# Graph network of four layers: register load and window turn behind the rest gathers, scatter ahead of z, nine terms innermost

## The chip, the cores and the metric

The kernel runs on one core of one Trainium2 chip. The metric is the device time of one execution in microseconds (us). The engines are PE (TensorE matmuls; PEld is its loading of weights), DVE (VectorE), ACT (ScalarE), POOL (GpSimd) and SP (SyncE, which issues transfers here). Each engine runs its own instruction stream in order; semaphores tie the streams together.

## The reference

Four graph layers follow each other on 3125 nodes of 16 features and 103125 edges sorted by destination. Each normalizes x, takes the positive part as h, and adds the layer's result to x:

```python
# first layer: 3 rounds, hidden width 9
e_in = concatenate([X[edge_dst], X[edge_src]])          # per edge
msgs = mlp3(e_in, fe...)                                # 32 -> 9 -> 9 -> 9
m = segment_sum(msgs, edge_dst)
X = mlp3(concatenate([X, m]), fx...)
# second layer: weights from 4 edge features, mean, root, batch norm
msg = einsum('ei,eio->eo', v[src], (e @ enet_w.T + enet_b).reshape(-1, 16, 16))
# third layer: weights from 8 edge features (eight terms and a bias: nine)
transformed = einsum('eij,ej->ei', (ef @ kernel + bias).reshape(-1, 16, 16), nf[pair[:, 1]])
aggregated = segment_sum(transformed, pair[:, 0])
# fourth layer: outer product of two node rows
messages = einsum('eu,ev,uvw->ew', x[row], x[col], W_tp)
```

## The kernel before

Edges are padded to 816 tiles of 128, in 102 groups of 8 tiles (NG). Every layer is a loop over groups in which each engine runs its own list of stages; `skewed` (L296) writes it out: at step s a stage with lag n works on group s - n, and stages stand on the engine's queue in the order of the list. Four steps make one turn of a hardware loop. Groups come in pairs (b = 0 and b = 1, even and odd); the destinations of a pair lie in one window of 128 nodes. Nearly all buffers are doubled by b.

First layer, windowed path, `message_round` (L989 on PE): the first linear map is done per node (tables A for destinations and B for sources), so that an edge's input is a row of A plus a row of B. Rows of A come out of the window: on PE `window_turns` (L792, even groups only) loads the window's start into a register (`start_of`, L331), turns that piece of the table by a matmul (L801) into `bank[0]`, ScalarE copies it to `win` (`window_copies`, L1218), and `window_gathers` (L805) multiplies one-hots with it (L822, 16 matmuls a group). Rows of B come in three ways: 3 or 2 tiles by indirect transfers that GpSimd issues (`fetches`, L604, which wait for `gs` of two groups before), 4 tiles by `rest_gathers` (L752, 16 matmuls at L765), and 1 or 2 more by `b_tile` (L748) inside `window_gathers`, behind its waits. VectorE selects and adds to `gs` (`rest_select9`, `both_sides`). PE then turns the input (L936), ScalarE applies relu into `tT`, PE multiplies with the second matrix (z, `z_of` L950, matmul L955), ScalarE makes `parts` of it (`z_parts`), VectorE the low part, and `window_scatters` (L827) adds the group to its window's sums (a lead at L790, eight matmuls at L840). VectorE adds finished windows to the sums (`window_sum`, which reads the window's start into a register too).

PE's order in a step of that layer before the change: window turn (even s), z of s - 2, scatter of s - 4, rest gathers of s, window gathers of s, input turn of s - 1. ScalarE's: copy of win, z's parts, relu of the turned input, and in round 0 two narrowings of one-hots to 8 bits, which are stored for the later rounds. Round 0 also makes the one-hots themselves on VectorE; rounds 1 and 2 load them.

Third layer: per group PE turns the gathered rows, multiplies by the nine weight blocks (`y_of`, L960), ScalarE copies the bias term to `yw` (`y_bias`, L1186), VectorE multiplies the eight other terms by the edge features into `yw` (L1581, four per group) and reduces over nine (L1584), where `yw` is laid out tile, term, output: the reduce's innermost step is 16 floats. Then come one-hots of 456 columns (L1651), the spreading of the message on GpSimd, and 16 scatter matmuls (L915).

## Time and profile before

| | before |
|---|---|
| median of 3 runs | 3167.8 us (3166.97 to 3184.54) |
| profiled execution | 3167.71 us, span 3165.9 us |
| PE, DVE, ACT, POOL busy | 81%, 75%, 27%, 50% of the span |
| mean granted TensorE clock | 0.889 of full |

The span is what the trace covers, from the first instruction to the last. Busy time counts what an engine executes; register loads, branches and waits are not in it. Rounds 0, 1 and 2 of the first layer take the stretches from about 128 to 620 us, 660 to 1055 us and 1093 to 1500 us, the second layer up to about 1980 us, the third from 2015 to 2670 us, the fourth the rest.

### The profile page before, as it was taken

The page shows a single profiled execution, that of the slowest core. Times are in us where ns is not written, and L with a number is a line of the kernel's source. Part 1 is how long each engine was busy: PE and PEld are TensorE (multiplying, and loading weights), DVE is VectorE, ACT ScalarE, POOL GpSimd, SP SyncE. Part 2 cuts the span into 40 slices and gives each one's busy share as a digit, 9 for nine tenths or more (in the row PEclk, how much of TensorE's full clock was granted, in tenths as well). Part 3 has the DMA queues.
Part 4 walks back from the last instruction along what each step waited for, and adds up shares of the span by engine and source line. Part 5 has one row for each costly group of instructions (what it writes and reads, how often), then busy time and mean ns, then how long its engine had stood idle before and what let it go on. Part 6 is the DMA issues. An engine that isn't in the chain of part 4 may idle for free. (4 is left out here: it accounts for less than half of the span.)

```text
span 3165.9 us, 91124 instructions
## 1 busy us (share of the span) xinstructions
PE 2568.3 (81%) x27610; PEld 2042.0 (64%) x27611; DVE 2383.8 (75%) x6524; ACT 862.9 (27%) x2563; POOL 1577.1 (50%) x1945
## 2 busy tenths in 40 slices
PE   0388888778888688888687777699999997999997
PEld 0376677667777577776576666566666665666666
DVE  3588888745555355655688888699999997999995
ACT  0156565512222122222111111122222222111111
POOL 3266666447777266776588887155555553000000
PEclk7577777769999787999799999699999998999997
DMA  6255555334454244454233332000000000111110
GB/s 78 59 155 151 152 152 152 114 85 119 120 122 120 59 105 104 123 123 109 46 76 74 76 76 63 12 22 20 22 22 21 20 22 16 32 31 31 31 31 6
DMA packets 300020, 233.63 MB, mean 74 GB/s; under 512 B 105740, under 2 KB 286892, under 8 KB 299948
## 3 DMA queue, kind: packets, MB, share of 16 engines
q1 hardware_dynamic: 251860, 225.94, 25.0%
q0 software_dynamic: 35296, 6.22, 4.5%
q10 hardware_dynamic: 12792, 0.55, 0.5%
q8 instruction: 40, 0.66, 0.1%
q14 instruction: 32, 0.26, 0.0%
HBM read 204.42 MB, written 28.11 MB: 73 GB/s over the span
## 5 line engine op out<-in xcount | busy, mean ns | idle before, releaser
L619 POOL DMA_INDIRECT g<-table_b,rows x765 | 767.7, 1004 | 210.1 <-issue 209.7
L915 PE MATMUL bank<-ohm,ohY 128*112 128x456 f16 x3264 | 670.7, 358 | 33.1 <-DVE ohY L1639 30.2
L915 PEld LDWEIGHTS bank<-ohm,ohY 128*112 128x112 f16 x3264 | 415.2, 130 | 244.4 <-DVE ohY L1639 32.5
L596 POOL TENSOR_TENSOR ohY<-parts,q7d 128x896 f16<-128x896 f16 x204 | 344.5, 1709 | 347.9 <-DVE parts L1629 347.9
L1651 DVE TENSOR_SCALAR ohm<-iota_m,m4s 128x456 f16<-128x456 f16 x1632 | 426.0, 348 | 18.9 <-PE bank L915 14.9
L765 PE MATMUL bank<-tabB,ohY 128*128 128x126 f16 x4896 | 421.8, 247 | 6.5 <-DVE ohY L1506 4.8
L765 PEld LDWEIGHTS bank<-tabB,ohY 128*128 128x128 f16 x4896 | 359.3, 108 | 45.2 <-issue 21.2
L619 POOL DMA_INDIRECT ohm<-table_h,rows x306 | 320.0, 1046 | 77.7 <-issue 77.7
L781 PE MATMUL bank<-tabH,ohY 128*128 128x224 f16 x2040 | 224.1, 267 | 113.4 <-DVE ohY L1506 104.5
L1529 DVE TENSOR_REDUCE g<-bank 128x36 f32<-128x504 f32 x306 | 206.6, 675 | 137.5 <-PE bank L765 136.4
L822 PE MATMUL bank<-win,ohX 128*128 128x9 f16 (+1 forms) x8160 | 285.0, 169 | 0.0
L781 PEld LDWEIGHTS bank<-tabH,ohY 128*128 128x128 f16 x2040 | 194.3, 101 | 131.5 <-issue 114.4
L822 PEld LDWEIGHTS bank<-win,ohX 128*128 128x128 fp8e4 (+1 forms) x8160 | 259.1, 97 | 3.1
L1160 ACT ACTIVATE tT<-bank,sc 72x128 f32<-72x128 f32 x306 | 110.9, 362 | 543.8 <-PE bank L936 530.6
L973 PE MATMUL bank<-bd_y,tT 128*128 128x288 f32 x816 | 230.3, 426 | 3.1 <-ACT tT L1148 3.0
L955 PE MATMUL bank<-bd_e,tT 73*128 73x72 f32 x612 | 146.1, 324 | 92.5 <-ACT tT L1160 86.3
L1584 DVE TENSOR_REDUCE msg<-yw 128x128 f32<-128x1152 f32 x102 | 216.3, 2121 | 3.5
L1639 DVE TENSOR_TENSOR ohY<-parts,q7d 128x896 f16<-128x896 f16 x204 | 215.9, 1115 | 0.0
L613 POOL TENSOR_TENSOR rows<-work,ones_i 128x8 int32<-128x8 int32 x204 | 43.9, 215 | 321.2 <-DVE gs L1548 139.6
L1506 DVE TENSOR_SCALAR ohY<-bcY,pv 128x640 f16<-128x640 f16 (+1 forms) x516 | 187.6, 404 | 7.6 <-issue 4.8
L955 PEld LDWEIGHTS bank<-bd_e,tT 73*128 73x128 f32 x612 | 100.0, 205 | 138.0 <-ACT tT L1160 120.7
L1666 DVE TENSOR_TENSOR work<-bank,work 19x128 f32 (+1 forms) x204 | 57.4, 282 | 172.5 <-PE bank L840 116.2
(258 smaller groups left out, 3825.4 us busy)
## 6 DMA issues: line engine op xcount, KB each, us to landing
ohX<-onehots_x SPq DMA_DIRECT2D x408, 128.0 KB
ohX<-onehots_m SPq DMA_DIRECT2D x306, 128.0 KB
bcX<-rel_dst SPq DMA_DIRECT2D x102, 256.0 KB
bcY<-lo_src SPq DMA_DIRECT2D x155, 142.5 KB
bcY<-lo_src SPq DMA_DIRECT2D x103, 171.0 KB
bcX<-lo_src SPq DMA_DIRECT2D x100, 142.5 KB
onehots_x<-ohX SPq DMA_DIRECT2D x102, 128.0 KB
onehots_m<-ohX SPq DMA_DIRECT2D x102, 128.0 KB
```

The costliest lines, as they stand in the source:

```text
L596: ins = eng.tensor_tensor(spread7[b][:, :, p, :, :], parts[b][:, :, p * F:(p + 1) * F].unsqueeze(2).broadcast_to([128, GT, Q7, F]), q7s[:, ...
L619: eng.indirect_dma_start(dst[slot][:, t, :], None, tab[:, :], bass.IndirectOffsetOnAxis(at[:, b, t:t + 1], 0)) \
L765: mm = eng.matmul(bank[k][:, t * HI * f:(t + 1) * HI * f], oh[1][b][:, c, at * 128:(at + 1) * 128], view[:, p, c, :, :], start=(c == 0 and ...
L781: mm = eng.matmul(to[:, (at % 2) * HI * F:(at % 2 + 1) * HI * F], oh[1][b][:, c, at * 128:(at + 1) * 128], view[:, p, c, :, :], start=(c = ...
L822: mm = eng.matmul(bank[b][:, t * f:(t + 1) * f], from_x[:, t * 128:(t + 1) * 128], win[pair[1]][:, p * f:(p + 1) * f], start=p == 0, stop= ...
L915: mm = eng.matmul(acc[p][0:Q7 * F, 0:SPAN7], spread7[b][:, t, p, :, :].rearrange("p q f -> p (q f)"), ohm[b][:, t, 0:SPAN7], start=first a ...
L955: eng.matmul(ybank[b][:, 0:k], tT[b][0:k + 1, :], bd_e[0:k + 1, :, :].rearrange("p t o -> p (t o)"), start=True, stop=True).then_inc(s_z, 1)
L973: eng.matmul(to[c % len(to)][:, 0:per * k * F], tT[b][:, :], w[:, c * per:(c + 1) * per, :].rearrange("p t o -> p (t o)"), start=True, sto ...
L1529: return eng.tensor_reduce(dst, view, AX.X, ALU.max)
L1584: eng.tensor_reduce(msg[b][:, :, :], yw[:, :, 0:k, :].rearrange("p t k o -> p t o k"), AX.X, ALU.add).then_inc(s_msg, 1)
L1639: ins = eng.tensor_tensor(spread7[b][:, :, p, :, :], parts[b][:, :, p * F:(p + 1) * F].unsqueeze(2).broadcast_to([128, GT, Q7, F]), q7s[:, ...
L1651: ins = eng.tensor_scalar(ohm[b][:, t, 0:span], iota_m[:, 0:span], m[:, bass.ds(g * GT + t, 1)], None, ALU.is_equal)
```

## The change

Four edits:

- On PE, `window_turns9` takes the place of `window_turns` in the first layer. It stands behind the rest gathers, and writes to columns 128 to 145 of `ybank[1]` instead of `bank[0]`. The wait for the finished table goes to the first rest gather. The scatter is first in the step, ahead of z.
- `window_gathers` does its wait for a free bank (`gather_read`) ahead of the wait for the one-hots, for width 9 for both parities.
- On ScalarE the copy of `win` reads the other bank and stands behind z's parts.
- In the third layer `yw` is laid out tile, output, term: multiply and bias copy write that order, the multiply reads PSUM and edge features in it, the reduce reads dense runs of nine.

```diff
+    WIN_AT = 128
...
-        yw = sb("yw", [128, GT, K2, F])
+        yw_flat = sb("yw", [128, GT * F * K2])
+        yw = {k: yw_flat[:, 0:GT * F * k].rearrange("p (t o k) -> p t o k", o=F, k=k) for k in (K1, K2)}
...
                 def gather_group(g, b, pair):
+                    if table_done is not None and isinstance(g, int) and g == 0:
+                        eng.wait_ge(s_td, table_done * 4)
                     eng.wait_ge(s_oh[1], base + g + 1)
...
+            def window_turns9(base):
+                def window_group(g, b, pair):
+                    if b:
+                        return
+                    start = start_of(eng, pair)
+                    wait_reuse(eng, s_hi, base, g, 1, 3)
+                    eng.matmul(ybank[1][:, WIN_AT:WIN_AT + 2 * HID], tab_w[0:2 * HID, bass.ds(start, WIN)],
+                               ident16b[0:2 * HID, 0:2 * HID], start=True, stop=True).then_inc(s_wt, 2)
+                return window_group
...
                     eng.wait_ge(s_wc, xbase + g + (2 - b))
+                    if f == HID or b:
+                        gather_read(eng, free, fbase, g, per, turned)
                     if lbase is None:
                         eng.wait_ge(s_oh[0], g + 1)
                     else:
                         eng.wait_ge(s_lx[slot_of(b, pair)], loads_by(lbase, g, slot_of(b, pair)))
-                    if b:
-                        gather_read(eng, free, fbase, g, per, turned)
...
-                        skewed(eng, [(0, window_turns(r + 1, s_in, base, 1, 2 * HID)), (2, middle[1]),
-                                     (4, window_scatters(base, P9, 2 * HID + 1, lbase)),
-                                     (0, rest_gathers(base, tabB, 4, lambda b: (2 + b,), MORE)),
+                        skewed(eng, [(4, window_scatters(base, P9, 2 * HID + 1, lbase)), (2, middle[1]),
+                                     (0, rest_gathers(base, tabB, 4, lambda b: (2 + b,), MORE, r + 1)),
+                                     (0, window_turns9(base)),
                                      (0, window_gathers(base, HID, s_in, base, 1, lbase, False, MORE)),
                                      (1, middle[0])])
...
-                        eng.activation(yw[:, c * per:(c + 1) * per, k - 1, :], y[:, :, k - 1, :],
+                        eng.activation(yw[k][:, c * per:(c + 1) * per, :, k - 1], y[:, :, k - 1, :],
...
-                        skewed(eng, [(0, window_copies(base, 2 * HID)), (2, z_parts(base, used_by(s_sc, base))),
-                                     (1, turn)] + [(4, narrow_m)] * first)
+                        skewed(eng, [(2, z_parts(base, used_by(s_sc, base))),
+                                     (0, window_copies(base, 2 * HID, ybank[1], WIN_AT)), (1, turn)] +
+                               [(4, narrow_m)] * first)
...
-                        y = banks[c % len(banks)][:, 0:per * k * F].rearrange("p (t k o) -> p t k o", k=k, o=F)
-                        e = ea[:, bass.ds(g * GT + c * per, per), :].unsqueeze(3)
-                        eng.tensor_tensor(yw[:, c * per:(c + 1) * per, 0:k - 1, :], y[:, :, 0:k - 1, :],
-                                          e.broadcast_to([128, per, k - 1, F]), ALU.mult).then_inc(s_yr, 1)
+                        y = banks[c % len(banks)][:, 0:per * k * F].rearrange("p (t k o) -> p t o k", k=k, o=F)
+                        e = ea[:, bass.ds(g * GT + c * per, per), :].unsqueeze(2)
+                        eng.tensor_tensor(yw[k][:, c * per:(c + 1) * per, :, 0:k - 1], y[:, :, :, 0:k - 1],
+                                          e.broadcast_to([128, per, F, k - 1]), ALU.mult).then_inc(s_yr, 1)
                     eng.wait_ge(s_yr, g * n + (n + ybase))
-                    eng.tensor_reduce(msg[b][:, :, :], yw[:, :, 0:k, :].rearrange("p t k o -> p t o k"), AX.X,
-                                      ALU.add).then_inc(s_msg, 1)
+                    eng.tensor_reduce(msg[b][:, :, :], yw[k], AX.X, ALU.add).then_inc(s_msg, 1)
```

## Rows read from the trace of the kernel before

**Rows 1.** Waits, 700 to 1000 us: us in total, times, longest us.

```profile
POOL rows L613 <- DVE gs L1548: 24.2, 37, 1.7
PE bank L801 <- issue: 22.7, 40, 1.2
PE bank L955 <- ACT tT L1160: 20.7, 39, 0.5
```

**Rows 2.** Order of time, round 1: start us, us, engine, line, count [idle before].

```profile
902.62 0.28 PE L936 MATMUL bank<-ident,gs 128*72 128x128 f32 x1
...
903.43 0.44 PE L955 MATMUL bank<-bd_e,tT 73*128 73x72 f32 x2 [0.53 <-ACT tT L1160]
...
903.83 0.61 PE L840 MATMUL bank<-ohX,parts 128*19 128x128 fp8e4 x8
...
904.37 1.19 PE L765 MATMUL bank<-tabB,ohY 128*128 128x126 f16 x16
...
905.39 0.67 PE L748 MATMUL bank<-tabB,ohY 128*128 128x126 f16 x8
...
906.31 0.28 PE L936 MATMUL bank<-ident,gs 128*72 128x128 f32 x1
...
906.94 0.18 PE L801 MATMUL bank<-ident16b,work 18*128 18x18 f16 x1 [0.35 <-issue]
...
907.29 0.19 ACT L1224 ACTIVATE win<-bank 128x18 f16<-128x18 f32 x1 [0.22 <-PE bank L801]
...
909.08 0.42 PE L748 MATMUL bank<-tabB,ohY 128*128 128x126 f16 x4
...
909.74 0.28 PE L936 MATMUL bank<-ident,gs 128*72 128x128 f32 x1
...
913.43 0.28 PE L936 MATMUL bank<-ident,gs 128*72 128x128 f32 x1
...
917.41 0.28 PE L936 MATMUL bank<-ident,gs 128*72 128x128 f32 x1
```

**Rows 3.** PE's sequencer (PEldq) by line: ns min/median/max, first and last start.

```profile
L333 PEldq FUSED_REGOPS  x2: 51/110/168, 905.9 to 906.4; - x2
L333 PEldq TENSOR_LOAD <-first_i x1: 310/310/310, 906.0 to 906.0; - x1
...
L833 PEldq FUSED_REGOPS  x1: 85/85/85, 903.4 to 903.4; - x1
...
L758 PEldq FUSED_REGOPS  x1: 85/85/85, 903.6 to 903.6; - x1
...
L811 PEldq FUSED_REGOPS  x1: 100/100/100, 908.2 to 908.2; - x1
```

**Rows 4.** The window turn's line in round 0: durations, first and last start.

```profile
L801 PE MATMUL bank<-ident16b,work x51: 176/177/194, 127.9 to 601.9; 18*128 18x18 f16 x51
```

**Rows 5.** Two stretches: length, busy us by PE, PEld, DVE, ACT, POOL, clock, DMA.

```profile
145.00:620.00 475.00, 389.79 (x4931) 333.14 (x4931) 383.40 (x1563) 285.35 (x656) 295.13 (x395) 0.77 0.54 149
2040.00:2650.00 610.00, 589.27 (x4170) 415.30 (x4168) 581.37 (x1375) 172.19 (x736) 330.98 (x196) 1.00 0.07 21
```

**Rows 6.** Waits, 200 to 550 us (round 0).

```profile
DVE ohX L1515 <- ACT ohX L1163: 24.2, 36, 1.2
...
PE bank L801 <- issue: 17.4, 32, 1.1
```

**Rows 7.** Waits, 2100 to 2600 us (third layer).

```profile
PE bank L801 <- ACT gx L1231: 13.0, 30, 0.5
```

**Rows 8.** VectorE's reduces by shape: count, busy us, mean ns, idle before.

```profile
L1584 DVE TENSOR_REDUCE msg<-yw 128x128 f32<-128x1152 f32 x102 | 216.3, 2121 | 3.5
...
L1597 DVE TENSOR_REDUCE ohm<-bank 128x32 f32<-128x448 f32 x204 | 117.0, 614 | 2.1 <-PE bank L781 2.1
...
L1477 DVE TENSOR_REDUCE st<-X 114x28 f32<-114x448 f32 x4 | 2.5, 620 | 0.1
...
L1837 DVE TENSOR_REDUCE cs<-U 114x16 f32<-114x448 f32 x2 | 1.8, 898 | 0.1
```

More of the change, by code:

```diff
@@ L183, in gnn_program @@
         zr = [sb(f"zr{b}", [128, GT, HID]) for b in range(2)]
-        yw = sb("yw", [128, GT, K2, F])
-        iota_i = yw[:, :, :, :].rearrange("p t k o -> p (t k o)")[:, 0:SPAN4].bitcast(i32)
+        yw_flat = sb("yw", [128, GT * F * K2])
+        yw = {k: yw_flat[:, 0:GT * F * k].rearrange("p (t o k) -> p t o k", o=F, k=k) for k in (K1, K2)}
+        iota_i = yw_flat[:, 0:SPAN4].bitcast(i32)
         msg = [sb(f"msg{b}", [128, GT, F]) for b in range(2)]
@@ L750, in b_tile, with rest_gathers @@
                 return mm
-            def rest_gathers(base, tab, per_bank, banks_of, more=(0, 0)):
+            def rest_gathers(base, tab, per_bank, banks_of, more=(0, 0), table_done=None):
                 f = tab.shape[3]
@@ L1216, in product_his, with window_copies @@
                 return hi_group
-            def window_copies(xbase, two_f):
+            def window_copies(xbase, two_f, src=bank[0], at=0):
                 def copy_group(g, b, pair):
@@ L1223, in copy_group @@
                     wait_reuse(eng, s_xg, xbase, g, 1, 3)
-                    eng.activation(win[pair[1]][:, 0:two_f], bank[0][:, 0:two_f], ACT.Copy).then_inc(s_wc, 2)
+                    eng.activation(win[pair[1]][:, 0:two_f], src[:, at:at + two_f], ACT.Copy).then_inc(s_wc, 2)
                 return copy_group
```

## Prediction

> **What bounds the kernel now.** I read the shares per stage first, then the waits per stage, then the order of time of single steps.
>
> In rounds 1 and 2 of the first layer PE is paced by itself. In 300 us PE waits in two places only: 22.7 us ahead of the window turn (L801), put down to issue, and 20.7 us ahead of z (L955), for ScalarE's copy of the turned input [rows 1]. Nothing else on PE reaches 1 us. GpSimd's fetches come next: of the same 300 us it waits 24.2 us for the sums `gs` [rows 1].
>
> In order of time the two idles are plain. From one input turn (L936) to the next is one step. An odd step takes 906.31 - 902.62 = 3.69 us; z starts 0.81 us after L936, of which 0.53 us is idle [rows 2]. An even step begins with the window turn and takes 909.74 - 906.31 = 3.43 us, or, behind the loop's back edge (every second time), 917.41 - 913.43 = 3.98 us [rows 2]. So a pair takes 3.69 + (3.43 + 3.98)/2 = 7.40 us where the clock is full. Two rounds have 102 pairs.
>
> The even idle is the register load: it starts on PE's sequencer at 905.9 and L801 follows at 906.94, 1.02 us later, of which the load itself is 0.31 us [rows 2, 3]. The gathers and the turn already queued cover part of it.
>
> In round 0 VectorE also makes the one-hots and a pair takes (601.9 - 127.9)/50 = 9.48 us [rows 4]. PE is busy 390 of 475 us and VectorE 383, at a mean granted clock of 0.77 of the full one [rows 5]: the level moves between 1.2 and 2.4 GHz here. VectorE waits 24.2 us of 350 for ScalarE's narrowing [rows 6].
>
> In the third layer (nine terms) PE is busy 589.3 of 610 us, VectorE 581.4 [rows 5]; PE's idle, 20.7 us in all, is mostly the window turn again, 13.0 of 500 us on its largest line [rows 7].
>
> **The change, part by part.**
>
> *Scatter ahead of z (rounds 0 to 2).* Nothing is added. Now z waits until 0.81 us after L936 with the array idle. The eight scatter matmuls with their lead take 904.37 - 903.83 = 0.54 us [rows 2]; begun behind the turn (0.28 us) they end at 0.82, as z's input lands. What the scatter needs itself (parts, narrow one-hots, a free accumulator) is steps old: it had no wait in rounds 1 and 2 [rows 1]. An odd step becomes 0.82 + z 0.40 + rest gathers 1.02 + the remainder 906.31 - 905.39 = 0.92, in all 3.16 us: 0.53 us less. VectorE's window sum, which waits for the scatter, comes earlier and costs nothing.
>
 The load starts at about 1.26, the turn follows 1.02 later, at 2.28. The array has z and the rest gathers until 0.82 + 0.40 + 1.02 = 2.24. So the load is now hidden but for 0.04 us.
>
> It is paid back behind it. Until now win was copied a whole front half of a step ahead of its use; now the window gathers stand right behind. ScalarE's copy starts 907.29 - 906.94 = 0.35 us after the turn starts and takes 0.19 [rows 2]; a released PE matmul follows 0.05 later (estimate from z behind its copy). Then come two pieces of wait arithmetic that were run ahead before: `gather_read`, which moved in front, and L811 with 0.10 us [rows 3]; I take 0.2 us for both. The eight or four extra one-hot tiles don't help, since they too stand behind the wait for win. So the tiles start at 2.28 + 0.35 + 0.19 + 0.05 + 0.2 = 3.07, and the remainder is 909.74 - 909.08 = 0.66: 3.73 us, 0.30 more than the 3.43 now. With the back edge, whose 3.98 - 3.43 = 0.55 us now falls ahead of the scatter where queued work covers about half, 3.73 + 0.29 = 4.02, against 3.98. Mean of even steps: 0.17 us more.
>
> A pair gains 0.53 - 0.17 = 0.36; I take 0.35, and 102 x 0.35 = 36 us. Bounds: if the copy and the arithmetic cost 0.2 us more in each pair, 15 us; if all were hidden, GpSimd is next. It waits 24.2 us in 300/7.40 = 41 pairs, 0.59 us a pair, so no more than 60 us.
>
> *The same in round 0.* Odd steps gain as above. But there ScalarE has two narrowings of its own queued ahead of the copy of win, and the scatter waits for VectorE's one-hots of the step before, now with z behind it. PE's 17.4 us at L801 [rows 6] are exchanged for the wait on ScalarE. What VectorE could gain at most is its wait for ScalarE, 24.2 us in 350, 0.66 a pair or 33 us in the round. Nearer to nothing than to this, since VectorE is already at 383 of 475: I take 8 us. Lower end: 10 us lost, 0.2 a pair.
>
> *Gather read for both parities, the table wait, another bank for the turn.* The window turn now writes beside z and the turned input in ybank; its own wait (`s_hi`, three groups back) is long met. The wait for the table moves to the first rest gather. Nothing to price; both are between nothing and one wait per round.
>
> *Nine terms innermost (third layer).* The reduce reads 1152 elements 64 bytes apart in 2121 ns; a reduce of 448 takes 898 with that step and 620 without [rows 8]. The step costs (898 - 620)/448 = 0.62 ns an element, so the reduce should fall by about 0.7 us, and scaling 2121 by 620/898 gives 1.46. I take 0.7 of the 2.1. The multiply now steps through PSUM by 64 bytes: between its present time and 0.62 ns x 256 more for each of four. The PSUM reduce of 448 elements at that step takes 614, as the dense one from SBUF [rows 8], so nothing. ScalarE's bias copies write with a step now; it is busy 172 of 610 us [rows 5], so that is covered. All this is VectorE's time, hidden under PE, which has 0.2 us idle a group, and that for the register load, which is not moved in this layer. Cover gone, it would show up to those 20.7 us. I take 2 us, the tail of the last group and the start.
>
> The Trainium skill (SBUF — State Buffer, Door 1: The DMA port swizzle) gives PSUM lines of 8 bytes and says that any non-contiguous pattern there significantly slows matmuls. Carried to VectorE's reads it would add 0.64 us to a group's four multiplies and leave 0.06 of the reduce's 0.7; the 614 ns row speaks against that, and the sum is the same by both, since PE hides it; only the price of the second rival below would shrink, to about 6 us.
>
> Sum: 36 + 8 + 2 = 46 us off the profiled execution's 3167.7 (span 3165.9 and 1.8 around it), which is the median of the three runs, 3167.8, within 0.1: **3122 us**.
>
> **The rivals.**
>
> 1. The new wait takes back what the scatter gave. Place: the window gathers of even steps behind win. It decides if the chain from turn to tiles is 0.35 us a pair longer than my 0.79, say because ScalarE is still at z's parts when the turn ends. For it: in round 0 ScalarE is that busy. Against: it is idle 0.22 us before the copy now [rows 2], and z's parts would be done. Time: 3167.7 - 10 or so, 3145 to 3168, within 1%. Chance 0.24.
>
> 2. The third layer gains: VectorE sets its pace after all. Then up to 102 x 0.7 = 71 us, but PE's own idle leaves 21: 3122 - 21 = 3101, at the very end 3051. For it: VectorE is 95% busy there. Against: PE is at 97% and its largest wait is not for VectorE [rows 7]. Chance 0.12.
>
> 3. Slower: the register load is not covered. If the sequencer reaches it only when the array has drained, for example since it can't run ahead through the rest gathers, its 1.02 us lie open: 0.98 a pair more than I put in, 0.63 worse than now, 102 x 0.63 = 64 us, so 3232 (3170 if half is covered). It decides where more than 0.39 us lies open. Against: at 905.9 it started 0.41 us ahead of the input turn at 906.31 that stands before it [rows 2, 3], so the sequencer does run ahead of the array by about half of what the rest gathers take. Chance 0.12, half of it beyond 1%.
>
> The forecast (gains of 27 to 64 us, 3104 to 3141) has 0.52.
>
> **How the numbers follow.** A measurement of this kernel can tell about 1% (32 us, below 3136) from no change. Faster: of the forecast's 0.52 the part below 3136, 0.45, and rival 2's 0.12: 0.57. Within 1%: the forecast's 0.07, rival 1's 0.24 and half of rival 3, 0.06: 0.37. Slower: 0.06. The range reaches from 3085, which leaves out half of rival 2 (0.06), to 3168, which leaves out rival 3 (0.12): 0.18 outside.
>
> **What would show it.** Odd steps of rounds 1 and 2 at about 3.2 us with no idle ahead of z; L801 with next to no idle; instead a new idle of 0.6 to 0.8 us on PE, in even steps, ahead of L748 or L822, ended by ScalarE's copy of win; GpSimd waiting less for `gs`. In the third layer the reduce at about 1.4 us, the multiply unchanged, PE's share and the stage's length as before, and VectorE waiting for PE. I am wrong if the even idle stays at L801, if VectorE or GpSimd gets no work earlier though steps are shorter, or if the third layer's 51 pairs run faster than now by more than 0.4 us.

## The result, and the profile after

| | before | after |
|---|---|---|
| median, 12 runs each on one chip | 3180.8 us (3161.2 to 3194.3) | 3191.8 us (3187.1 to 3200.5) |
| profiled execution, span | 3167.7, 3165.9 us | 3200.5, 3198.8 us |
| mean granted clock | 0.889 | 0.889 |

The ratio is 1.0069, 95% interval 1.0042 to 1.0095: 0.7% slower, where 3122 us were forecast. Line numbers are those of the changed kernel from here on: the window turn is L816, its copy L1239, z L970, scatter L855 with its lead L794, rest gathers L769, extra tiles L750, window gathers L837, input turn L951, `gs` L1564.

Round by round (first to last input turn, from the trace) the first layer took 472.6, 381.6 and 391.8 us before and 509.0, 381.8 and 383.3 us after. So round 0 lost 36 us and rounds 1 and 2 together gained 8. The third layer, from its first to its last input turn, took 632.8 us before and 628.1 after; the scatter of the second, where nothing was to change, took 432.2 and 438.7.

These two executions differ by 33 us, the medians by 11: the profiled one was 13 us faster than its median before and 9 slower after. Rounds 1 and 2 can differ that much between executions of the same instructions: 381.6 and 391.8 us before, 401.3 and 379.8 in a kernel that differs in the third layer alone (e3 below). Round 0 differs less: it is 464 to 473 us in six traces with the old places of turn and copy, and 509 to 513 in five with the new ones. So the gain of rounds 1 and 2 lies between the 8 us of these traces and, as an estimate, 30, if all of the 22 us between the two differences belongs to them.

Busy time by stage of the changed kernel, round 0 and third layer (columns and stretches as in [rows 5], the second one moved by the 37 us that the layer starts later):

```profile
145.00:620.00 475.00, 374.07 (x4624) 323.99 (x4624) 357.38 (x1455) 269.31 (x605) 286.41 (x377) 0.75 0.52 141
2077.00:2687.00 610.00, 589.27 (x4174) 416.45 (x4171) 510.81 (x1385) 194.50 (x738) 333.14 (x198) 1.00 0.07 21
```

In round 0 PE and VectorE both got less done in the same time (389.79 and 383.40 us before). In the third layer VectorE was relieved of 71 us (581.37 before) and PE did the same (589.27). Its reduce and multiply (count, busy us, mean ns, idle before):

```profile
L1597 DVE TENSOR_TENSOR yw<-bank,ea 128x256 f32<-128x256 f32 x408 | 158.6, 421 | 21.6 <-ACT yw L1213 13.3 <-issue 0.2
L1600 DVE TENSOR_REDUCE msg<-yw 128x128 f32<-128x1152 f32 x102 | 138.0, 1353 | 3.5
```

The reduce fell from 2121 to 1353 ns [rows 8], the multiply kept its time (418 ns before).

Waits of round 0, 200 to 550 us (to be set beside [rows 6]):

```profile
POOL rows L615 <- DVE gs L1564: 79.7, 34, 3.2
...
PE bank L855 <- DVE ohm L1538: 59.0, 40, 2.2
DVE ohX L1531 <- ACT ohX L1178: 49.2, 37, 2.3
...
PE bank L750 <- ACT win L1239: 13.0, 35, 0.4
```

VectorE's wait for ScalarE's narrowing of the one-hots doubled (24.2 before), and the scatter, now first in PE's step, waits for one-hots more than three times as long (16.9 before).

Waits of round 1, 700 to 1000 us (beside [rows 1]):

```profile
DVE gs L1564 <- DMA g<-table_b,rows: 55.0, 36, 6.4
...
POOL rows L615 <- DVE gs L1564: 23.9, 33, 1.5
PE bank L750 <- ACT win L1239: 20.3, 38, 0.6
...
PE bank L794 <- DVE parts L1637: 11.9, 15, 1.1
```

Both of PE's old waits are gone; the one for `win` has come. New are 55.0 us in which VectorE waits for fetched rows (11.6 before) and the scatter's wait for VectorE's low part.

Order of time in round 1 (start us, us, engine, line, count [idle before]):

```profile
884.40 0.28 PE L951 MATMUL bank<-ident,gs 128*72 128x128 f32 x1
...
884.64 0.61 PE L855 MATMUL bank<-ohX,parts 128*19 128x128 fp8e4 x8
...
885.21 0.44 PE L970 MATMUL bank<-bd_e,tT 73*128 73x72 f32 x2
...
887.34 0.20 POOL L615 TENSOR_TENSOR rows<-work,ones_i 128x8 int32<-128x8 int32 x1 [0.59 <-DVE gs L1564]
887.42 0.28 PE L951 MATMUL bank<-ident,gs 128*72 128x128 f32 x1
...
888.09 1.03 POOL L621 DMA_INDIRECT g<-table_b,rows  x1 [0.27 <-issue]
...
888.39 0.16 PE L794 MATMUL bank<-ident16b 128*1 128x1 f16 x1 [0.68 <-DVE parts L1637]
...
889.43 0.94 POOL L621 DMA_INDIRECT g<-table_b,rows  x1 [0.31 <-issue]
...
890.68 0.95 POOL L621 DMA_INDIRECT g<-table_b,rows  x1 [0.30 <-issue]
...
891.52 0.43 PE L750 MATMUL bank<-tabB,ohY 128*128 128x126 f16 x4 [0.55 <-ACT win L1239]
...
894.21 0.23 DVE L1564 TENSOR_TENSOR gs<-bank,g 128x72 f32<-128x72 f32 x1 [1.49 <-DMA g<-table_b,rows]
...
894.66 0.20 POOL L615 TENSOR_TENSOR rows<-work,ones_i 128x8 int32<-128x8 int32 x1 [0.45 <-DVE gs L1564]
```

The odd step from 884.40 to 887.42 has no idle and takes 3.02 us: the forecast's step works. But GpSimd's rows show a ring. It starts the fetches of a pair at 887.34, has issued three at 891.63, the rows land and `gs` is made from 894.21 to 894.44, and only that frees the buffer for the fetches at 894.66: 7.32 us, where PE's two steps, at their shortest, take 6.6 to 6.8 (3.02 and 3.60 or 3.79). The clock isn't needed to hold the pair there. From 1275 to 1415 us, in round 2, the granted clock is the full one throughout, and a pair still takes 7.37 us:

```profile
1275.00:1415.00 140.00, 117.34 (x1921) 101.58 (x1920) 81.60 (x243) 37.91 (x133) 102.31 (x149) 1.00 0.54 123
```

### The profile page after: what moved, and what is told of

The parts are those of the page before. It is cut to its first block and busy times, and to the rows that moved or that the text cites. A ratio compares the mean times of both kernels' runs of the same rounds, so it can differ in the third digit from the quotient of the medians.

```text
span 3198.8 us, 91271 instructions
## 1 busy us (share of the span) xinstructions
PE 2590.4 (81%) x27610; PEld 2064.2 (65%) x27611; DVE 2304.1 (72%) x6524; ACT 892.9 (28%) x2563; POOL 1595.2 (50%) x1945
## 5 line engine op out<-in xcount | busy, mean ns | idle before, releaser
L621 POOL DMA_INDIRECT g<-table_b,rows x765 | 778.8, 1018 | 208.0 <-issue 207.6
L598 POOL TENSOR_TENSOR ohY<-parts,q7d 128x896 f16<-128x896 f16 x204 | 344.3, 1709 | 343.3 <-DVE parts L1644 343.3
L1666 DVE TENSOR_SCALAR ohm<-iota_m,m4s 128x456 f16<-128x456 f16 x1632 | 446.4, 449 | 91.5 <-PE bank L930 91.5
L769 PE MATMUL bank<-tabB,ohY 128*128 128x126 f16 x4896 | 430.7, 250 | 12.2 <-DVE ohY L1522 8.7
L769 PEld LDWEIGHTS bank<-tabB,ohY 128*128 128x128 f16 x4896 | 393.8, 113 | 18.8 <-issue 16.1
L785 PE MATMUL bank<-tabH,ohY 128*128 128x224 f16 x2040 | 240.2, 280 | 107.1 <-DVE ohY L1522 98.3
L785 PEld LDWEIGHTS bank<-tabH,ohY 128*128 128x128 f16 x2040 | 203.9, 105 | 130.3 <-issue 103.1
L837 PE MATMUL bank<-win,ohX 128*128 128x9 f16 (+1 forms) x8160 | 284.9, 169 | 0.0
L837 PEld LDWEIGHTS bank<-win,ohX 128*128 128x128 fp8e4 (+1 forms) x8160 | 258.7, 97 | 3.1
L750 PE MATMUL bank<-tabB,ohY 128*128 128x126 f16 x1836 | 185.5, 242 | 75.9 <-ACT win L1239 72.7
L1654 DVE TENSOR_TENSOR ohY<-parts,q7d 128x896 f16<-128x896 f16 x204 | 236.5, 1317 | 0.0
L1564 DVE TENSOR_TENSOR gs<-bank,g 128x72 f32<-128x72 f32 x306 | 71.3, 233 | 185.0 <-DMA g<-table_b,rows 159.8
L750 PEld LDWEIGHTS bank<-tabB,ohY 128*128 128x128 f16 x1836 | 133.7, 105 | 91.7 <-issue 68.4
L1229 ACT ACTIVATE ohm<-ohm,sc 128x640 f16<-128x640 f32 x102 | 84.4, 828 | 372.8 <-DVE ohm L1623 372.8
```

Of the source, the lines that this page charges most:

```text
L598: ins = eng.tensor_tensor(spread7[b][:, :, p, :, :], parts[b][:, :, p * F:(p + 1) * F].unsqueeze(2).broadcast_to([128, GT, Q7, F]), q7s[:, ...
L621: eng.indirect_dma_start(dst[slot][:, t, :], None, tab[:, :], bass.IndirectOffsetOnAxis(at[:, b, t:t + 1], 0)) \
L750: mm = eng.matmul(bank_cols, oh[1][b][:, c, at * 128:(at + 1) * 128], view[:, p, c, :, :], start=(c == 0 and p == 0), stop=(c == 1 and p = ...
L769: mm = eng.matmul(bank[k][:, t * HI * f:(t + 1) * HI * f], oh[1][b][:, c, at * 128:(at + 1) * 128], view[:, p, c, :, :], start=(c == 0 and ...
L785: mm = eng.matmul(to[:, (at % 2) * HI * F:(at % 2 + 1) * HI * F], oh[1][b][:, c, at * 128:(at + 1) * 128], view[:, p, c, :, :], start=(c = ...
L837: mm = eng.matmul(bank[b][:, t * f:(t + 1) * f], from_x[:, t * 128:(t + 1) * 128], win[pair[1]][:, p * f:(p + 1) * f], start=p == 0, stop= ...
```

## The experiments

Each kernel was timed beside the kernel before on the same chip; ratios are to that, with 95% intervals. Rounds are first to last input turn in the profiled execution, us.

| kernel | ratio | round 0 | round 1 | round 2 |
|---|---|---|---|---|
| before | 1 | 472.6 | 381.6 | 391.8 |
| after | 1.0069 (1.0042 to 1.0095) | 509.0 | 381.8 | 383.3 |
| e1 scatter first | 0.9993 (0.9963 to 1.0022) | 471.0 | 382.3 | 376.6 |
| e2 turn behind | 1.0533 (1.0481 to 1.0585) | 511.7 | 442.6 | 449.1 |
| e3 layout | 0.9976 (0.9943 to 1.0010) | 470.3 | 401.3 | 379.8 |
| e4 z first in round 0 | 1.0095 (1.0063 to 1.0126) | 513.3 | 386.8 | 380.5 |
| e12 e2, tiles ahead | 1.0531 (1.0477 to 1.0585) | 511.3 | 443.2 | 460.0 |
| e5 after, four buffers | 0.9839 (0.9801 to 0.9876) | 511.8 | 346.0 | 345.6 |
| e6 before, four buffers | 0.9987 (0.9952 to 1.0021) | 471.7 | 376.7 | 385.9 |
| e7 rest gathers first | 1.0032 (1.0008 to 1.0056) | 548.9 | 352.8 | 353.4 |
| e8 e7, four buffers | 0.9941 (0.9915 to 0.9967) | 533.1 | 343.0 | 344.0 |
| e9 e5, old round 0 | 0.9688 (0.9643 to 0.9734) | 470.7 | 345.4 | 344.3 |
| e13 e9, tiles ahead | 0.9687 (0.9642 to 0.9733) | 464.3 | 346.0 | 345.5 |
| e10 e5, narrowing early | 0.9570 (0.9525 to 0.9615) | 430.5 | 344.0 | 344.1 |
| e15 after, narrowing early | 0.9876 (0.9848 to 0.9905) | 451.3 | 376.7 | 384.5 |
| e14 before, narrowing early | 0.9912 (0.9876 to 0.9947) | 445.6 | 384.5 | 381.1 |
| e16 before, both | 0.9843 (0.9803 to 0.9884) | 432.9 | 372.6 | 380.4 |
| e11 e10, old round 0 | 0.9604 (0.9576 to 0.9632) | 434.1 | 344.3 | 343.6 |

### The parts alone

My first theory was that the scatter, waiting ahead of z for one-hots of the same VectorE step, cost round 0; the rivals were the new wait for `win`, and the third layer or the clock.

**e1**, from the kernel before:

```diff
-(0, window_turns(...)), (2, middle[1]), (4, window_scatters(...)), (0, rest_gathers(...)), ...
+(0, window_turns(...)), (4, window_scatters(...)), (2, middle[1]), (0, rest_gathers(...)), ...
```

> The kernel before with one part alone: the scatter ahead of z. Theory 1 (the loss is round 0, where the scatter waits for one-hots that VectorE makes in the same step, and z with all the rest of PE's step now stands behind that wait): round 0 gets longer by 20 to 40 us against the kernel before, with PE waiting for the one-hots of m (VectorE) for some 80 us of 350; rounds 1 and 2 are shorter by at most 10 us each, because the register load stays where it was; so 3190 to 3215 us, ratio 1.003 to 1.012. Theory 2 (the loss is the new wait for the copy of win, which this kernel does not have): round 0 as before, rounds 1 and 2 lose the 0.53 us of idle in each odd step, 54 us in all at most; ratio 0.983 to 0.995. Theory 3 (the third layer or the clock makes the loss): ratio 1.000 +- 0.003.

Round 0 did not change. The scatter did wait for the one-hots, 49.1 us of 350, and it cost nothing: the theory falls. Round 1 kept its length and round 2 took 376.6 us, where the kernel before, e3 and e14 took between 380 and 392 with the old order; round 1 of the same three differs by 20 us. By itself this part is worth nothing that the ratio shows.

**e2**, from the kernel before, PE's and ScalarE's lists (it has the earlier wait for a free bank too, not shown):

```diff
-(0, window_turns(...)), (2, middle[1]), (4, window_scatters(...)), (0, rest_gathers(...)), ...
+(2, middle[1]), (4, window_scatters(...)), (0, rest_gathers(...)), (0, window_turns9(base)), ...
-(0, window_copies(...)), (2, z_parts(...)), (1, turn)
+(2, z_parts(...)), (0, window_copies(..., ybank[1], WIN_AT)), (1, turn)
```

> The kernel before with one part alone: register load and window turn behind the rest gathers, copy of win behind z's parts; z stays ahead of the scatter and the third layer is as before. Theory 1 (the scatter ahead of z is what hurts, in round 0 alone): round 0 within 12 us of before, rounds 1 and 2 shorter by 0 to 10 us each, since the wait of PE moves from the turn to the copy of win; ratio 0.994 to 1.001. Theory 2 (the new wait for the copy of win takes more than it gives): round 0 longer by 20 us or more, for there ScalarE has two narrowings ahead of the copy; rounds 1 and 2 no shorter; ratio 1.004 to 1.010. Theory 3 (third layer or clock): 1.000 +- 0.003.

No theory of mine allowed 5%. Round 0 lost 39 us, as in the changed kernel, and each later round some 60. Waits of PE in round 1, 740 to 1040 us:

```profile
PE bank L969 <- ACT tT L1174: 37.3, 68, 0.6
...
PE bank L749 <- ACT win L1238: 18.1, 33, 0.6
```

z (L969 here) now waits in every step, 68 times against 40 before: at the head of the step the turn had covered it in the even ones. And the granted clock was lower. The same 320 us of round 1 (columns as in [rows 5]) before and in e2:

```profile
720.00:1040.00 320.00, 270.98 (x4284) 234.30 (x4282) 188.67 (x551) 84.37 (x296) 229.66 (x343) 0.97 0.50 120
```

```profile
720.00:1040.00 320.00, 261.49 (x3656) 223.12 (x3655) 161.91 (x469) 72.43 (x254) 195.82 (x291) 0.85 0.42 102
```

By the granted clock over each step of round 1 (from the trace), e2 has 21 odd steps at 2.4 GHz, with a mean of 3.68 us, and 29 that were partly at 1.2 GHz, with 4.64; before it was 45 and 5. Of steps at the full clock alone, a pair is 7.97 us against 7.38, 0.59 longer, about the size of the new wait; the rest of the 1.2 us that a pair got longer lies in the steps at the lower clock.

**e3**, third layer alone:

```diff
-yw = sb("yw", [128, GT, K2, F])
+yw = {k: yw_flat[:, 0:GT * F * k].rearrange("p (t o k) -> p t o k", o=F, k=k) for k in (K1, K2)}
```

> The kernel before with one part alone: the third layer's nine terms innermost. My prediction's step: the reduce falls from 2121 to 1350 ns, hidden under PE, and the stage keeps its length: ratio 0.998 to 1.001. The rival that the layout costs something (the strided bias copy on ScalarE, 0.23 us in place of 0.20, or PSUM read with a step): ratio above 1.003. The rival that VectorE sets the pace of that layer: 20 us less, ratio 0.994 or below.

The ratio shows no difference; the interval holds anything from 18 us less to 3 more. The traces show a small one. From its first to its last input turn the third layer took 625.8 us here and 632.8 before. It took 625.8 to 628.7 in all eleven traces with the new layout, and 631.9 to 636.7 in all seven with the old one: some 6 us less, where 2 were forecast.

**e4**, the changed kernel with the old order of z and scatter in round 0:

```diff
-(4, window_scatters(...)), (2, middle[1]), (0, rest_gathers(...)), ...
+(2, middle[1]), (4, window_scatters(...)), (0, rest_gathers(...)), ...   # round 0
```

> The changed kernel with one thing undone in round 0 alone: there z stands ahead of the scatter again; rounds 1 and 2 and the third layer are as changed. Theory 1 (the order of scatter and z in round 0 is all of the loss there): round 0's pair of steps goes from 10.10 back to 9.3 to 9.5 us, 30 to 37 us less than the changed kernel, so against the kernel before ratio 0.993 to 1.000, and PE's wait for the one-hots of m falls from 85 us in 350 to about 25. Theory 2 (the copy of win behind the narrowings makes the loss in round 0): round 0 stays at 10 us a pair or within 10 us of it; ratio 1.004 to 1.010.

Round 0 stayed at 513 us, though the wait for one-hots went to 17 us. So it isn't that order; with e1 and e2, what is left is the place of the turn and its copy.

**e12**, e2 with work ahead of the wait:

```diff
-eng.wait_ge(s_wc, xbase + g + (2 - b))
     gather_read(...)
     b_tile(...)                      # extra tiles, which don't need win
+eng.wait_ge(s_wc, xbase + g + (2 - b))
+lead(bank[b])                        # one small matmul takes the wait
```

> The kernel with the turn alone moved behind the rest gathers (1.053 of the kernel before), and in each step the extra one-hot tiles, which don't need win, ahead of the wait for win; the single matmul that takes that wait stands behind them. Theory C (the 0.55 us of idle ahead of win, beside the one ahead of z, bring the half clock, and that is most of the 60 us a round): the four tiles fill 0.42 us of the idle, the granted clock of rounds 1 and 2 goes from 0.84 to 0.93 or more, and each of them loses 35 us or more: ratio 1.005 to 1.03. Theory L (the order itself makes a longer loop between the engines, the clock only follows): rounds 1 and 2 gain no more than the 0.42 us in 51 pairs, 21 us each: ratio 1.035 to 1.045.

Neither: no gain. Full-clock even steps fell from 4.29 to 4.13 us and odd ones rose from 3.68 to 3.88 with the added matmul; the clock over rounds 1 and 2 was 0.86 and 0.80, against 0.85 and 0.83 in e2. So shortening the idle ahead of `win` did not bring the clock back. The idle ahead of z stands in all steps of e2 and e12; where the scatter covers it (the changed kernel) the clock is 0.91 and 0.94, and where it stands in odd steps alone (before) 0.96 and 0.91. That is an order of cases, not a proof.

### The ring of fetches

**e5** and **e6**, the changed kernel and the one before with:

```diff
-g1 = [sb(f"g1{b}", [128, GT, HID]) for b in range(2)]
+g1 = [sb(f"g1{k}", [128, GT, HID]) for k in range(4)]
```

> The changed kernel with four buffers in place of two for the rows that GpSimd fetches, so that a fetch waits for the sum gs of three or four groups back and not two. Theory F (in rounds 1 and 2 of the changed kernel the loop fetch, landing, gs, next fetch sets a pair at about 7.3 us, so PE's gain can't show): GpSimd's wait for gs and VectorE's wait for the fetched rows go below 10 us in 300, even steps at full clock fall from 3.9 to 4.2 us to about 3.6, and the two rounds gain 20 to 50 us against the changed kernel; ratio to the kernel before 0.990 to 1.001. Theory W (the wait for the copy of win, 0.55 us in each even step, and the half-clock steps that such idles bring set the pace): rounds 1 and 2 within 8 us of the changed kernel; ratio 1.004 to 1.010.

> The kernel before with the same four buffers for fetched rows. Theory F: PE sets the pace there with its own idles (the register load and the wait ahead of z), so at most 10 us, ratio 0.996 to 1.001; GpSimd's wait for gs falls, VectorE's wait for the rows too. If fetching sets the pace already before the change: ratio 0.990 or below, and the even steps behind 3.43 us grow rarer.

(Semaphores and readers follow the four buffers.) e5 gains 2.3% on the changed kernel, e6 nothing that shows: rounds 1 and 2 of the changed kernel were held by the ring, those of the kernel before by PE. The ring's legs, as means of round 1 in the changed kernel, are 0.23 us from `gs` to the next fetch (0.22 in the median, so the joint has no slack), 4.30 to the end of the third issue, 2.83 to the start of the next `gs` and 0.23 for it, in all 7.6. In e5 the fetches start 0.47 us ahead of the `gs` that they had to wait for, and the pair takes 6.85. GpSimd's waits for `gs` are gone, and PE has its full clock. VectorE's wait for the rows did not go below 10 us, as theory F had said; it is 37.5. e5, 740 to 1040 us, and its 320 us of round 1:

```profile
POOL g L621 <- issue: 52.1, 210, 0.3
DVE gs L1565 <- DMA g<-table_b,rows: 37.5, 40, 2.0
```

```profile
720.00:1040.00 320.00, 285.90 (x4728) 249.56 (x4725) 200.54 (x604) 93.48 (x326) 257.17 (x374) 1.00 0.56 133
```

The two rounds gained 73 us, half as much again as I had expected at most, and most of the half-clock steps went too: the changed kernel had a clock of 0.91 in this stretch.

The waits name what holds the pair now: GpSimd itself. It issues without a wait but for 0.15 to 0.32 us between two issues, and is busy for 257.17 of 320 us with these gaps on top. One pair's five fetches take it 6.85 us, where PE's two steps at their shortest sum to 6.6 to 6.8. All six changed kernels with four buffers stand at 6.79 to 6.85 us between the fetches of one pair and the next in rounds 1 and 2, whatever their order on PE.

**e7** and **e8**, the changed kernel and e5 with another order:

```diff
+(0, rest_gathers(...)), (0, window_turns9(base)), (2, middle[1]), (4, window_scatters(...)), ...
+(0, window_copies(...)), (2, z_parts(...)), (1, turn)
```

> The changed kernel with PE's step in another order: rest gathers, register load and turn, z, scatter, window gathers, input turn, and ScalarE's copy of win ahead of z's parts; so z and scatter lie between the turn and the window gathers that wait for its copy. Theory W (the wait for the copy of win, and the clock that falls with it, is the cost of moving the turn): the 0.55 us of PE's wait for win goes, the wait of z for tT stays away too because the rest gathers cover it, round 0 comes back to 9.4 us a pair or less, rounds 1 and 2 to about 7.2 or less; ratio to the kernel before 0.980 to 0.995. Theory F (fetching sets the pace): rounds 1 and 2 stay at 7.4 to 7.6 a pair, ratio 0.993 to 1.002, the gain of round 0 alone. Theory S (round 0 suffers from the scatter's wait for the one-hots of m): that wait is later in the step and covered, so as theory W for round 0.

> The order of the run before (rest gathers first) and the four buffers together. Theory F and W both: rounds 1 and 2 at 6.6 to 7.1 us a pair, 25 to 45 us a round less than before; ratio 0.965 to 0.985. Theory W alone: the same as the run without the four buffers, within 0.3%.

Rounds 1 and 2 gain with two buffers already, 30 us each, as theory W had it (7.02 us a pair) and theory F had not allowed: here the last leg of the ring, from the third issue to `gs`, takes 1.86 us and not 2.83. So the ring's length isn't fixed; it goes with PE's order. Why this leg is shorter wasn't tried. With four buffers the order is worth 2 us a round more than e5's, which is within what executions differ by; GpSimd holds both. Round 0 is worse still, 549 and 533 us; theories W and S fall there.

### Round 0

In round 0 another ring closes. VectorE may write the next one-hots of x (L1531) into a buffer when ScalarE has narrowed the last ones in it (L1178). The narrowing stands behind relu, relu behind the input turn, and that comes one step of PE after the window gathers that read these one-hots. The changed kernel in order of time:

```profile
407.44 0.49 DVE L1531 TENSOR_SCALAR ohX<-bcX,part_f 128x1024 f16<-128x1024 f16 x1 [1.52 <-ACT ohX L1178]
...
408.58 0.55 PE L837 MATMUL bank<-win,ohX 128*128 128x9 f16 x16
...
409.09 0.30 PE L951 MATMUL bank<-ident,gs 128*72 128x128 f32 x1
...
411.60 1.02 PE L855 MATMUL bank<-ohm,parts 128*19 128x128 f16 x8 [2.20 <-DVE ohm L1538]
...
415.37 0.43 PE L750 MATMUL bank<-tabB,ohY 128*128 128x126 f16 x4 [0.33 <-ACT win L1239]
...
416.04 0.29 PE L951 MATMUL bank<-ident,gs 128*72 128x128 f32 x1
...
416.63 1.04 ACT L1178 ACTIVATE ohX<-ohX 128x1024 fp8e4<-128x1024 f16 x1
...
417.81 0.48 DVE L1531 TENSOR_SCALAR ohX<-bcX,part_f 128x1024 f16<-128x1024 f16 x1 [2.01 <-ACT ohX L1178]
```

From one-hots to one-hots it is 10.37 us, and all that PE waits for between 409.09 and 416.04 is in it. Over the round the time from the end of the one-hots to the narrowing is 7.24 (even) and 7.65 us before, 7.85 and 8.45 after; the next one-hots follow the end of the narrowing by 0.14 us in the median in both, so the ring has next to no slack at that joint (in the even groups of the changed kernel alone it is 0.65). With the narrowing's 1.04, 0.43 and 0.47 in the mean to the next one-hots and their 0.49 it makes 9.4 and 10.15 us, which are the pairs of the two kernels (9.36 and 10.10): it was taut before the change too.

**e9**, e5 with the old order of PE and ScalarE in round 0 alone:

```diff
+if lbase is None:
+    skewed(eng, [(0, window_turns(...)), (2, middle[1]), scat, rest] + tail)
+else:
     skewed(eng, [scat, (2, middle[1]), rest, (0, window_turns9(base))] + tail)
```

> The changed kernel with four buffers for fetched rows, and in round 0 alone the old order on both engines (turn at the head of PE's step, z ahead of the scatter, copy of win at the head of ScalarE's). Theory P (place of the turn costs round 0, the fetch ring held back rounds 1 and 2): round 0 back at 9.3 to 9.4 us a pair (470 to 475 us for the round), rounds 1 and 2 at 6.85, so 35 to 42 us less than with four buffers alone: ratio to the kernel before 0.968 to 0.976. Rival (round 0's length goes with the four buffers or with the third layer's layout, not with the order): round 0 stays above 9.8 us a pair, ratio 0.98 to 0.988.

As theory P has it: 41 us of round 0 come back.

**e10**, e5 with the narrowing a step earlier, and **e15**, the same in the changed kernel with its two buffers:

```diff
     # in relu_group, round 0
...
-    eng.activation(ohx8[b], oh[0][b][:, 0, :], ACT.Copy, saturate=False).then_inc(s_x8, 1)
-[(4, narrow_m)] * first
+[(4, narrow_m), (0, narrow_x)] * first     # the same narrowing, at the end of the step
```

> The changed kernel with four buffers, and in round 0 ScalarE narrows the one-hots of x at the end of its step, a step earlier, and no longer behind the relu that waits for PE's input turn. Theory N (in round 0 the later input turn delays relu, so the narrowing, so VectorE's next one-hots, whose wait for it rose from 24 to 49 us in 350): VectorE's wait for the narrowing falls below 15 us in 350 and round 0 gets 20 us or more shorter than with four buffers alone: ratio 0.970 to 0.978. Theory C (round 0 is longer because PE's new idles bring TensorE's half clock more often, 0.71 against 0.77 of full): the wait falls but the round stays within 8 us: ratio 0.981 to 0.988.

> The changed kernel with the narrowing of the one-hots of x a step earlier on ScalarE in round 0, and nothing else (two buffers for fetched rows, as changed). Theory N (the narrowing behind the later relu is the cause of round 0's loss): VectorE's wait for it goes from 49 us in 350 to below 10, the round from 509 us to 450 or less, rounds 1 and 2 unchanged; ratio to the kernel before 0.982 to 0.992. Rival (both buffers and narrowing are needed, since with two buffers the fetches hold round 0 too): round 0 above 485 us, ratio 0.997 to 1.006.

Theory N holds: 81 us of round 0 in e10, more than it said, and 58 in e15, to 451 us where it said 450 or less. e15, 200 to 500 us:

```profile
POOL rows L615 <- DVE gs L1565: 36.3, 31, 2.2
...
PE bank L750 <- ACT win L1240: 15.7, 33, 0.9
```

VectorE's wait for the narrowing, 43.0 us of these 300 in the changed kernel, isn't in the list any more, though PE still waits for `win` as before. The clock of round 0 rose too, from 0.75 to 0.80. With two buffers the round keeps 21 us more than with four: the fetches hold it next.

**e14**, **e16** and **e11** set the same edits beside the old order: the kernel before with the narrowing early; with that and four buffers; and e10 with the old order in round 0.

> The kernel before with the narrowing a step earlier in round 0, and nothing else. If VectorE's wait for the narrowing (24 us in 350 before) sets the pace of round 0 there too: 25 to 40 us less, ratio 0.987 to 0.992. If not, since the wait of the window turn for its register and that ahead of z stand in PE's step: less than 12 us, ratio above 0.995.

> The kernel before with four buffers for fetched rows and the narrowing a step earlier. Beside the changed kernel with the same two (0.957 of the kernel before) it gives what the change itself is worth once neither holds it back. My prediction's sum of 46 us: this kernel at 0.971 to 0.975. If the change is worth nothing of its own: 0.957 too. If only rounds 1 and 2 gain by it (0.7 us in each of 102 pairs): 0.978 to 0.985, given that round 0 gains by the narrowing here as there.

> The changed kernel with four buffers, the narrowing a step earlier, and round 0 in the old order of PE's and ScalarE's steps. Against the same with the new order in round 0 (0.957 of the kernel before, round 0 at 8.53 us a pair): if the new order is worth what I predicted for it in round 0 (8 us): ratio 0.959 to 0.960; if it is worth as much there as in rounds 1 and 2 (0.7 us a pair, 35 us): 0.967 to 0.969; if the old order is better with the narrowing out of the way: 0.954 or less.

The kernel before gains 27 us of round 0 by the narrowing as well, so that ring held it too. With the narrowing early in both, the change costs round 0 6 us with two buffers (445.6 and 451.3) and not 36. With both limits away the change can be read by itself: e16 takes 372.6 and 380.4 us for rounds 1 and 2, e10 344.0 and 344.1, 65 us less, as the third outcome for e16 had it; the third layer takes 636.7 and 626.8 us; round 0 is equal within 4 us in e16, e11 and e10. By the medians it is 77 us (3116.5 and 3039.2), and in rounds 1 and 2 GpSimd's own 6.8 us a pair stands in the way of more. e11 is 5 us slower than e10, within what executions of each differ by. e10 is the fastest, 0.957 of the kernel before (3039 us).

**e13**, e9 with the extra tiles ahead of the wait for `win` in rounds 1 and 2:

> The first kernel of this group (four buffers, round 0 in the old order), and in rounds 1 and 2 the extra one-hot tiles ahead of the wait for win. If that wait, 0.53 us in each even step, still lies open there: 0.42 less the matmul that takes the wait, about 0.3 us in 102 pairs, 30 us; even steps go from 3.78 to about 3.45, ratio 0.958 to 0.967. If another engine sets the pace at 6.85 us a pair by then (GpSimd, at 80% of the stretch, or VectorE's sums): less than 10 us, ratio within 0.003 of the first.

No gain, as the second outcome had it. Even steps fell from 3.79 to 3.6 us, and odd ones rose from 3.02 to 3.23, for the small matmul that takes the wait stands in every step; that alone would do. But GpSimd left no room either. It waits for `gs` no more (740 to 1030 us, all that it waits) and starts the rows of a pair every 6.8 us (order of time):

```profile
POOL g L621 <- issue: 46.8, 192, 0.3
```

```profile
851.44 0.22 POOL L615 TENSOR_TENSOR rows<-work,ones_i 128x8 int32<-128x8 int32 x1
...
858.27 0.23 POOL L615 TENSOR_TENSOR rows<-work,ones_i 128x8 int32<-128x8 int32 x1
...
865.12 0.22 POOL L615 TENSOR_TENSOR rows<-work,ones_i 128x8 int32<-128x8 int32 x1
```

Which of the two holds e13 this run can't tell.

## Why the prediction was wrong

*Odd steps of rounds 1 and 2: right.* 3.16 us was forecast, 3.02 came in the median at the full clock, with no idle ahead of z.

*Even steps: right in kind.* The register load is hidden, the wait for `win` came where it was put, at 0.55 us against the 0.6 to 0.8 of the forecast; e5's even steps are 3.60 and 3.79 where 3.73 and 4.02 were said. With four buffers the pair is 6.85, better than the 7.05 of the sum.

*"GpSimd is next, so no more than 60 us": the step that failed in rounds 1 and 2.* As a bound on GpSimd's own work it was good: 7.40 less 0.59 is 6.81 us a pair, and with four buffers it issues at 6.79 to 6.85. But I took GpSimd's 24.2 us of waiting [rows 1] for room that a faster PE could use, with two buffers as well. This wait is a joint of a ring: fetch, landing, `gs`, next fetch. Before the change the fetch already followed its `gs` by 0.22 us in the median, so there was no slack at that joint; the slack lay ahead of `gs` alone, where the rows had mostly landed (VectorE waited 11.6 us in 300, nearly all of it ahead of 740 us). The legs of before add up to 0.23 + 4.24 + 2.81 + 0.23 = 7.5 us, and of these only what the rows lay ready could be gained. In the changed kernel VectorE waits for the rows and that leg is still 2.83. Four buffers in the changed kernel (e5) gave the gain, four in the kernel before (e6) nothing. The forecast's 36 us became 8 in the traces, less than two executions of one kernel can differ by, and 65 without the ring.

*"What the scatter needs itself is steps old": wrong in size.* It waits 11.9 us in 300 for the low part. With four buffers that is 4.2 us, so most of it went with the ring.

*Round 0, "I take 8 us", down to 10 us lost: failed by 44 us.* These 44 and the 28 us missing from rounds 1 and 2 are most of the 78 by which the profiled execution missed 3122. I read VectorE's wait for ScalarE [rows 6] as a bound on what could be gained, not as the place where a ring closes. What the change adds to PE's work and waits between window gathers and input turn lengthens that ring directly; which piece does most of it isn't shown (PE's wait for `win` is 13.0 us of 350). e1 and e4 show that the order of scatter and z has no part in it, e9 that the old places of turn and copy bring it back, e14 and e15 that the late narrowing is the link: with it out of the way, 6 us of the 36 are left.

*Third layer: right in kind.* The reduce was forecast at 1.4 us and is 1.35; the layer got 4.7 us shorter where 2 were forecast, and some 6 over all traces (e3). The rule on PSUM lines of 8 bytes that the prediction cites from the Trainium skill (SBUF — State Buffer, Door 1: The DMA port swizzle) speaks of matmuls. Carried to VectorE's reads it would have made the four multiplies slower; at 421 ns against 418 this trace doesn't show that.

*The rivals.* The outcome, within 1% and on the slower side, was none of them. Rival 1's wait came and was no longer than forecast; rival 3's didn't, no idle is left at L816; the third layer gained some 6 us, not the 21 or 71 of rival 2. (Rival 3's 3232 left out the 10 us of the other gains; with them it is 3222.) What is open is why so many steps of e2 fell to the half clock, and why the last leg of the fetch ring is shorter in e7.

## What to carry to other kernels

A wait in the profile is room only if the engine waited for doesn't itself wait, further round, for the one that waits. Before pricing a gain, follow each buffer round (who fills it, who reads it, who frees it) and look at the joints: where a refill follows its release at once (0.22 us and 0.14 us here, in the median), the ring is taut, and every wait that the change adds on it is paid. When a change shows nothing, loosen the suspected ring in both kernels, by another pair of buffers or an earlier release: a gain in the changed one alone says that the change works, and what held it. Then look at what holds it next: here it was GpSimd, whose fetches of a pair took 6.8 us with four buffers under every order of PE that was tried on the changed kernel.

## What the hardware showed that was not expected

Small idles went together with a lower clock that cost as much as they did. With 0.55 us of idle ahead of z in every step, and 0.55 ahead of the window gathers in every second, more than half of the odd steps of e2 ran partly at 1.2 GHz (mean clock 0.85 of round 1), and the round lost 60 us where the steps at the full clock explain about 30; with four buffers the changed kernel has 1.00 from 720 to 1040 us. Filling most of the second idle (e12) didn't bring the clock back, so that the idles are the cause isn't shown.
